# An eight-tile tail with two sets of buffers in a written-out order, and the low halves of the expert weights on GpSimd alone

**Profile.** The page is one execution under the profiler, slowest core; times in us unless marked ns, Lnnn a source line. Parts: engine busy times, 40 slices in busy tenths (PEclk is TensorE's granted clock), DMA queues, the critical chain, the costliest instruction groups (busy, mean ns, idle before and its releaser), DMA issues.

```text
span 831.9 us, 18238 instructions
## 1 busy us (share of the span) xinstructions
PE 708.8 (85%) x5240; PEld 562.4 (68%) x5240; DVE 567.6 (68%) x1663; ACT 514.1 (62%) x992; POOL 360.5 (43%) x644
## 2 busy tenths in 40 slices
PE   5675776761998999999999999999999999986763
PEld 4554665651887778888887888878888788764421
DVE  3769888763555543455688778778778877876762
ACT  4677666430434344545777877877877877766753
POOL 1533777767123133445453535535445354454110
PEclk9796555555999999999999999999999999998765
DMA  7646576233487656324343434436454354343222
GB/s 246 202 153 200 171 217 212 94 118 115 109 203 185 150 104 114 52 44 70 54 84 71 79 71 79 84 59 84 84 79 72 71 90 72 60 71 68 48 57 51
DMA packets 154573, 88.29 MB, mean 106 GB/s; under 512 B 104924, under 2 KB 149615, under 8 KB 154481
## 3 DMA queue, kind: packets, MB, share of 16 engines
q1 hardware_dynamic: 139889, 67.95, 33.3%
q0 software_dynamic: 14304, 18.92, 13.2%
q10 hardware_dynamic: 288, 0.27, 0.1%
HBM read 33.50 MB, written 31.32 MB: 78 GB/s over the span
## 4 chain that ended last, share of the span: by engine, by line
PE 64%; DVE 15%; ACT 7%; issue 5%; POOL 4%; DMA 4%; SPq 1%; ACTq 0%; DVEq 0%; POOLq 0%
PE ps L1352 62%; DMA xa<-in_x 2%; PE ps L1355 2%; DVE nt L988 2%; DVE stat L963 2%; POOL x_rows L624 1%; ACT hh L875 1%; ACT hq L880 1%; POOL sent L596 1%; DVE nt L994 1%; ACT xn L688 1%; DMA hqT<-hq 1%; ACT xn L678 1%; DVE rows L1017 1%; DVE hh L1237 1%
## 5 line engine op out<-in xcount | busy, mean ns | idle before, releaser
L624 POOL DMA_INDIRECT x_rows<-by,meta x78 | 125.4, 1608 | 289.4 <-ACT by L817 263.6
L1352 PE MATMUL ps<-bxT,w1h 128*128 128x256 f16 x1248 | 209.4, 275 | 13.9 <-issue 8.3
L1352 PE MATMUL ps<-w2h,hidh 128*128 x624 | 171.5, 275 | 0.0
L1352 PE MATMUL ps<-bxT,w1l 128*128 128x256 f16 x624 | 171.4, 275 | 0.0
L1352 PE MATMUL ps<-w2l,hidh 128*128 x624 | 171.1, 274 | 0.0
L1352 PE MATMUL ps<-w2h,hidl 128*128 x624 | 171.0, 274 | 0.0
L806 ACT ACTIVATE hid<-ps,bcols 128x256 f32<-128x256 f32 x312 | 126.8, 469 | 47.9 <-PE ps L1352 43.1
L1159 DVE CAST hidh<-hid 128x512 f16<-128x512 f32 x156 | 69.0, 442 | 115.3 <-PE ps L1352 64.4
L1352 PEld LDWEIGHTS ps<-bxT,w1h 128*128 x1248 | 120.9, 98 | 36.5 <-issue 14.9
L1161 DVE TENSOR_TENSOR hidl<-hid,hidh 128x512 f16<-128x512 f32 x156 | 108.1, 693 | 5.4
L596 POOL DMA_INDIRECT sent<-rows,x_slot x64 | 67.0, 1046 | 40.9 <-DVE x_slot L1069 22.1
(11 more groups left out here) (193 smaller groups left out, 1294.7 us busy)
## 6 DMA issues: line engine op xcount, KB each, us to landing
stage<-in_L_ffn_w SPq DMA_DIRECT2D x32, 512.0 KB, 5.3
xa<-in_x SPq DMA_DIRECT2D x8, 512.0 KB, 4.6
x_rows<-xa SPq DMA_DIRECT2D x8, 512.0 KB, 6.4
xe_all<-x_rows SPq DMA_DIRECT2D x16, 256.0 KB, 2.9
out<-xe_all SPq DMA_DIRECT2D x16, 256.0 KB, 2.4
sent<-zrow SPq DMA_DIRECT2D x9, 265.0 KB
xe_all<-in_L_ffn_w_gate SPq DMA_DIRECT2D x4, 512.0 KB, 5.5
xe_all<-in_L_ffn_w_up SPq DMA_DIRECT2D x4, 512.0 KB, 4.5
```

Source lines behind the costliest of these rows:

```text
L624: g.indirect_dma_start(x1_rows, bass.IndirectOffsetOnAxis(tail_ids(meta[n % 2][:], U32)[:, h, :], 0), by[:, h, :], None, compute_op=ALU.ad ...
L1352: return nc.tensor.matmul(out_, lhsT, rhs, start=first, stop=last)
```

**Starting point.**

| what | value |
|---|---|
| median time of 3 runs | 832.91 us (832.23 to 833.1) |
| the profiled execution's time | 833.76 us |
| its span | 831.9 us |
| TensorE busy over the span | 708.8 us (85%) |
| VectorE busy | 567.6 us (68%) |
| ScalarE busy | 514.1 us (62%) |
| GpSimd busy | 360.5 us (43%) |
| last scatter-add of the expert stage ends | 757.0 us |
| the subtraction for a low half, 128x1024, on GpSimd: median | 2124 ns for w2, 2129 ns for w1 |
| first and last low half on VectorE start | 19.6 us, 145.1 us |

**Computes.**

```python
x = x + xattn0(layernorm(x), ctx)      # [4, 1024, 256], context of 77 rows per batch
x = x + moe(layernorm(x))              # top 2 of 8 experts, hidden 1024, gelu
x = x + xattn1(ctx, ctx, layernorm(x))
x = x + ffn(layernorm(x))              # the stage that the tail consists of

def ffn(x):                            # ternary weights, 8-bit integers in rows
    g = bitlinear(x, w_gate)           # [tokens, 1024]
    u = bitlinear(x, w_up)
    h = jnp.square(jax.nn.relu(g)) * u
    return bitlinear(h, w_down)

def act_quant(x):                      # in bitlinear, one scale for each row
    scale = 127.0 / jnp.clip(jnp.max(jnp.abs(x), axis=-1, keepdims=True), EPS, None)
    return jnp.clip(jnp.round(x * scale), -128.0, 127.0) / scale
```

**Patch.** Tiles after number 24 alternate between the old buffers and a second set: `hh`, `hq` and `hqT` lie for every second tile in the space of the expert weights `w1h`, and its gate and up products go to PSUM banks 0 and 1. The down products of the tail and its transposed probabilities get banks of their own. The periods of the tail, a loop before, are written out for every engine. VectorE's passes over the ternary weights move ahead of the splits of pairs 2 and 3 in periods 0 to 5. VectorE's low halves go to GpSimd, behind its sends.

```diff
+TAIL = NBLK - TILE0 - 1
+LATE, LATE_DOWN = 14, 23
...
+        hh_b = w1h[:, 0:2, :].rearrange("p a n -> p (a n)").bitcast(F32)
+        hq_b = w1h[:, 2, :].bitcast(BF16)
+        hqT_b = w1h[:, 3, :].bitcast(BF16).rearrange("p (k n) -> p k n", k=KH)
...
+        down_late_ps = ps[:, 2, 0:D]
+        probsT_late = ps[0:M, 3, 0:TPU * P]
...
+        def second(t):
+            return t > TAIL and (t - TAIL) % 2 == 1
+        def inner_of(t):
+            return hh_b if second(t) else hh[:]
+        def gate_of(t):
+            return ps[:, 0, :] if second(t) else gate_ps
...
 # SyncE
-                    sp.wait_ge(down_mm, t)
-                sp.dma_start_transpose(out=hqT[:], in_=hq[:]).then_inc(hqT_made[t % 2], 16)
+                    sp.wait_ge(down_mm, t if t <= TAIL else t - 1)
+                sp.dma_start_transpose(out=turned_of(t), in_=integers_of(t)).then_inc(hqT_made[t % 2], 16)
...
 # GpSimd, front
                 if u is not None:
                     numbered(u)
                     send(u)
                 if more is not None:
-                    for q in range(1, 4):
+                    for q in range(4):
                         low_half(4 * more + q)
...
 # ScalarE, tail (its first and last tiles)
-            for n in range(NBLK, STEPS):
...
+            rectified(24, 0)
+            squared(24, 0)
+            rectified(24, 1)
+            squared(24, 1)
+            xT3_out(14)
+            rectified(25, 0)
+            squared(25, 0)
+            norm4(13)
+            exps3(14)
+            rectified(25, 1)
+            probsT3_out(14)
+            squared(25, 1)
+            scaled_inner(24)
+            integers(24)
...
+            rectified(30, 0)
+            squared(30, 0)
+            rectified(30, 1)
+            scaled_inner(29)
+            squared(30, 1)
+            integers(29)
+            rectified(31, 0)
+            squared(31, 0)
+            rectified(31, 1)
+            squared(31, 1)
+            scaled_inner(30)
+            integers(30)
+            scaled_inner(31)
+            integers(31)
...
 # VectorE, front
-                if part_at(n, "halves") is not None:
-                    low_half(4 * part_at(n, "halves"))
...
 # VectorE, blocks
-                if more:
-                    split(n + 1, 2)
-                    split(n + 1, 3)
                 if n in SUMS:
                     tern_sums(2 * SUMS.index(n))
                     tern_sums(2 * SUMS.index(n) + 1)
...
+                if more:
+                    split(n + 1, 2)
+                    split(n + 1, 3)
                 if tile_at(n - TILE0 - 2) is not None:
                     x4(n - TILE0 - 2)
...
 # TensorE, tail (a middle stretch)
+            up(28, 0)
+            gate(28, 0)
+            gate(28, 1)
+            gate(29, 0)
+            up(28, 1)
+            up(29, 0)
+            gate(29, 1)
+            down_late(25)
+            up(29, 1)
+            down_late(26)
```

More of the change, by code:

```diff
@@ L324, in tile_at, with integers_of, turned_of, up_of @@
             return n if 0 <= n < TILES else None
+        def second(t):
+            return t > TAIL and (t - TAIL) % 2 == 1
+        def inner_of(t):
+            return hh_b if second(t) else hh[:]
+        def integers_of(t):
+            return hq_b if second(t) else hq[:]
+        def turned_of(t):
+            return hqT_b if second(t) else hqT[:]
+        def gate_of(t):
+            return ps[:, 0, :] if second(t) else gate_ps
+        def up_of(t):
+            return ps[:, 1, :] if second(t) else up_ps
         def half_of(ap, half):
@@ L502, in _ @@
                 load_block(n)
-            for n in range(STEPS):
+            for n in range(NBLK):
                 if unit_at(n, "load") is not None:
@@ L539, in _ @@
                         sp.dma_start_transpose(out=turned[:], in_=tern_rows[w]).then_inc(tern_back, 16)
+            load_x2(15)
+            turned_integers(13)
+            turned_inner(24)
+            output(11)
+            turned_inner(25)
+            turned_integers(14)
+            turned_inner(26)
+            turned_inner(27)
+            turned_integers(15)
+            output(12)
+            turned_inner(28)
+            turned_inner(29)
+            output(13)
+            turned_inner(30)
+            turned_inner(31)
+            output(14)
+            output(15)
             for s in range(2):
@@ L819, in weighted, with rectified, squared, relu_squared @@
                 last.then_inc(by_made, 1)
-            def relu_squared(t, half):
-                dst = half_of(hh, half)
+            def rectified(t, half):
                 if t:
-                    act.wait_ge(hq_made, t)
+                    act.wait_ge(hq_made, t if t <= TAIL else t - 1)
                 act.wait_ge(gate_mm, 2 * t + half + 1)
-                a.activation(dst, gate_ps, ACT.Relu).then_inc(relu_made, 1)
+                a.activation(half_of(inner_of(t), half), gate_of(t), ACT.Relu).then_inc(relu_made, 1)
+            def squared(t, half):
+                dst = half_of(inner_of(t), half)
                 act.wait_ge(relu_made, 2 * t + half + 1)
                 a.activation(dst, dst, ACT.Square).then_inc(relu2_made, 1)
+            def relu_squared(t, half):
+                rectified(t, half)
+                squared(t, half)
             def xT3_out(k):
@@ L840, in probsT3_out @@
                     act.wait_ge(attn3_mm, k)
-                a.activation(prT3[:], probsT_ps, ACT.Copy).then_inc(probsT3, 1)
+                a.activation(prT3[:], probsT_late if k >= LATE else probsT_ps, ACT.Copy).then_inc(probsT3, 1)
             def scaled_pair(dst, src, numbers, done, width):
@@ L869, in exps3, with scaled_inner, integers, rounded @@
                 last.then_inc(probs3, 1)
-            def rounded(t):
+            def scaled_inner(t):
                 k, j = divmod(t, TPU)
                 act.wait_ge(h_scale, t + 1)
-                a.activation(hh[:], hh[:], ACT.Identity, bias=magic[:, 0:1], scale=hm[k % 2][:, 3, j:j + 1])\
+                a.activation(inner_of(t), inner_of(t), ACT.Identity, bias=magic[:, 0:1], scale=hm[k % 2][:, 3, j:j + 1])\
                  .then_inc(h_round, 1)
+            def integers(t):
+                free = t - 1 if t <= TAIL else t - 2
                 if t:
-                    act.wait_ge(hqT_made[(t - 1) % 2], 16 * ((t - 1) // 2) + 16)
+                    act.wait_ge(hqT_made[free % 2], 16 * (free // 2) + 16)
                 act.wait_ge(h_round, t + 1)
-                a.activation(hq[:], hh[:], ACT.Identity, bias=unmagic[:, 0:1]).then_inc(hq_made, 1)
+                a.activation(integers_of(t), inner_of(t), ACT.Identity, bias=unmagic[:, 0:1]).then_inc(hq_made, 1)
+            def rounded(t):
+                scaled_inner(t)
+                integers(t)
             def tern_values(n):
@@ new lines, in _ @@
+            squared(24, 0)
[11 more added lines that the diff above has]
+            integers(24)
+            rectified(26, 0)
+            scaled_inner(25)
+            norm3(15)
+            squared(26, 0)
+            rectified(26, 1)
+            xT3_out(15)
@@ new lines, in _ @@
+            squared(26, 1)
+            integers(25)
+            rectified(27, 0)
+            squared(27, 0)
+            norm4(14)
+            exps3(15)
+            rectified(27, 1)
+            squared(27, 1)
+            probsT3_out(15)
+            scaled_inner(26)
+            integers(26)
+            scaled_inner(27)
+            integers(27)
+            rectified(28, 0)
+            squared(28, 0)
+            rectified(28, 1)
+            squared(28, 1)
+            rectified(29, 0)
@@ new lines, in _ @@
+            squared(29, 0)
+            norm4(15)
+            rectified(29, 1)
+            scaled_inner(28)
+            squared(29, 1)
+            integers(28)
+            rectified(30, 0)
[10 more added lines that the diff above has]
+            integers(30)
@@ L1017, in low_rows @@
                 v.tensor_tensor(halves[:, :, D:2 * D], xn2[:], halves[:, :, 0:D], ALU.subtract).then_inc(rows_low, 1)
[L1019 to L1025, removed]
             def gate_max(u):
@@ L1045, in picked_experts @@
                 step(last)
-                step(v.tensor_copy(ex2[s][:].rearrange("p (j k) -> p j k", k=TOP), topi[:, :, 0:TOP]))
+                o.did(v.tensor_copy(ex2[s][:].rearrange("p (j k) -> p j k", k=TOP), topi[:, :, 0:TOP]))
+                o.sync()
                 step(v.tensor_tensor(hot[s][:], iota8[:].unsqueeze(1).to_broadcast([P, TJ * TOP, E]),
@@ L1232, in gated @@
             def gated(t, half):
-                dst = half_of(hh, half)
+                dst = half_of(inner_of(t), half)
                 dve.wait_ge(up_mm, 2 * t + half + 1)
                 dve.wait_ge(relu2_made, 2 * t + half + 1)
-                v.tensor_tensor(dst, dst, up_ps, ALU.mult).then_inc(h_made, 1)
+                v.tensor_tensor(dst, dst, up_of(t), ALU.mult).then_inc(h_made, 1)
             def inner_scale(t):
```

(136 more changed lines are left out.)

**After the run.** New time over old: 0.9925, so faster.

The changed kernel takes 826.78 us (825.54 to 827.55, 4 runs) against 833.0 us for the kernel before on the same chip: ratio 0.9925, 95% interval 0.9907 to 0.9942, so 6.2 us faster. The forecast was 16.5 us.

The account below looks back on a forecast made before the run. The tail was taken as bound by no engine but by each tile's 8.36 us round through single `hh`, `hq` and PSUM banks. 832.9 - 14 (tail) - 2 (front) - 0.5 (ternary passes) gave about 816.5 us, range 807 to 827.

Parts of the forecast that it names:

- VectorE loses 9.7 us and GpSimd has some slack, net gain 2 us: Front: VectorE loses eight subtractions of 1.22 us, GpSimd gains eight of 2.12 us, 17 us; net gain 2 us.
- GpSimd becomes the limit and its eight subtractions cost 17 us: Front, strongest way to end slower: full 17 us cost, tail gives back only 10, about 840 us; chance of slower 0.06.
- The moved ternary passes give 1 us or nothing: VectorE's moved ternary passes fill its wait for the last gelu pairs: 1 us or nothing, counted as 0.5.
- Two sets let the tail's tiles overlap, 14 us: Tail: with two buffer sets tiles 25 to 31 overlap in pairs; gain about 15 us, 14 counted for fixed-order waits.
- the three quarters assumed: Tail: busiest engine's assumed share of the time; 43 / 0.75 is 57 us in place of 72.

**Why the prediction was right in direction and wrong in size.**

The change gave 6.2 us, not 16.5: one of its three parts, all low halves of the expert weights computed by GpSimd, cost 11.8 us where the forecast had counted a gain of 2 us. This is the step that failed. A second part, the earlier passes over the ternary weights, gave 7 us more than was counted and hid most of that loss. So the right direction was in part luck: with the new tail and the moved low halves but the passes left where they were, the kernel took 834.46 us, against 833.5 us for the kernel before timed beside it.

**The main cause.** Handing all low halves of the expert weights to GpSimd made its run of back-to-back subtractions 8.4 us long instead of 6.3 us. VectorE's first step of the inverse square roots, a small instruction on values in SBUF, meets this run in four periods and is held until it ends: 6.5 to 7.4 us instead of 4.1 to 4.3 us, on the chain that ended last. These four holds grew by 10.4 us in all, and the front took 212.1 us instead of 200.3 us. Of these 11.8 us, 3.8 us had come about before the four periods, where shorter holds of the same roots grew by 7.2 us together. How much of the 3.8 us is due to them, and how much to later loads into the staging buffers (one of 6.98 us, at 77.09 us, is on the chain), no run tells. With VectorE making one low half of four again, and all else as changed, the kernel took 815.0 us. With GpSimd's work left as changed, the roots' values kept in PSUM in the late periods and TensorE's rank products moved behind its logits, it took 816.2 us, and the hold of the first step was gone (0.16 us); with that move on TensorE alone it took 829.88 us, and the hold stayed (7.00 us in the second of the four periods).

- **"VectorE loses 9.7 us and GpSimd has some slack, net gain 2 us"**: wrong in sign. The forecast set busy time against idle time of each engine apart. VectorE did lose the 9.8 us of subtractions, but was busy 8.4 us more in the front, as a held instruction counts as busy. GpSimd waited 22.1 us for the slot numbers that VectorE computes for its sends, and this was read as room for more work; part of what delayed those numbers was GpSimd's own run. The sign was in the trace before: 17.5 us for eight additions on at most 8 elements in each partition, 2190 ns each, when the shortest took 160 ns.
- **"GpSimd becomes the limit and its eight subtractions cost 17 us"**, the way to end slower that was named: not what happened. In the run with the roots in PSUM, GpSimd did this work at 19.4 us a period, less than the 22.2 us that the held VectorE set and less than the 20.3 us before.
- **"The moved ternary passes give 1 us or nothing"**: the direction held, the size did not. They gave 7.7 us: put back alone, they made 834.46 us of 826.78 us. Only VectorE's wait was considered. What counted was ScalarE, whose fixed order rounds these weights before it multiplies the finished block of expert rows by the router's weights; it stood idle 7.12 us in the first of three such periods, and TensorE behind it. In the trace before, the distance from one weighted block to the next is 15.7, 14.6, 13.0 and 9.2 us there, 8.0 us more than four times the 11.1 us of the periods around them.
- **"Two sets let the tail's tiles overlap, 14 us"**: the mechanism was right, the size 3 us too large. The tail shrank from 74.9 to 64.0 us, and with the new tail alone the kernel took 821.89 us, 11.1 us less than the 833.0 us before. VectorE reached 45.0 us busy of 64.0, 70%, and not the three quarters assumed; 45.0 / 0.75 would be 60 us. Up to 800 us VectorE runs at 85%, behind it the last tiles hang on one another, and the last one's rounding, transpose, down products and addition stand alone, some 8 us, as they did before. How much another order would give back was not tried.

The Trainium skill, in "SBUF — State Buffer", section "Who interferes with whom", says that a VectorE instruction with two SBUF inputs contends with a GpSimd instruction that reads SBUF, and one with at most one SBUF input outside the two-port modes does not. The run with the roots in PSUM agrees: 0.15 to 0.17 us for each form with at most one SBUF input, 3.85 us for the next one with two. The first step of the roots, held in the changed kernel, has one SBUF input and its output in SBUF; by that rule it would have to run in a two-port mode to be held, and no record here shows an instruction's mode.

**What to carry to other kernels.**

Before work goes from VectorE to GpSimd, look in the trace for tiny VectorE instructions of several microseconds that end with a GpSimd instruction: they are waits booked as busy time, and here they grew when a subtraction was added to GpSimd's run. Price a move by what the other engine does in that moment, not by the sum of busy and idle times; if the work has to go there, try to keep small VectorE values in PSUM, which gained 13.7 us here over the same kernel with them in SBUF. And where one engine's fixed order puts side work ahead of the main work, what counts is how late that side work's inputs come, even if the engine that makes them has time to spare.

**What the runs showed of the hardware.**

- A held VectorE instruction did not get in between GpSimd instructions that follow one another without a gap: in the four late periods it waited for the run's end, 3.6 to 4.3 us for runs of three subtractions and 6.5 to 8.6 us for runs of four. Earlier in the same kernel, from 22 to 32 us, five of the small VectorE instructions took 1.9 to 2.1 us each beside a run of six, about one for each subtraction. What makes the two cases differ was not found.
- Not every VectorE instruction is held by such a run: in the changed kernel four layernorm statistics took 1.40 us across the start of GpSimd's run at 120.21 us, as the four ahead of it did, and the row maximum of values in PSUM took 0.48 us inside it.
- A wait added on GpSimd for something already done changed nothing: 826.7 against 826.78 us.
